# The rows of the maximum turned behind the half block of Q, and the low part of the negated maximum taken by GpSimd

**Trace summary.** How to read it: one execution, slowest core, us unless ns; L and a number is a source line. 1 busy time by engine, 2 the same in 40 slices (tenths; PEclk the granted TensorE clock), 3 DMA queues, 4 the chain that set the end, 5 groups by cost and what they waited for, 6 DMA issues and landing times.

```text
span 1718.8 us, 29337 instructions; the slowest of 8 cores (1712.8 to 1718.8 us)
## 1 busy us (share of the span) xinstructions
PE 1642.9 (96%) x11460; PEld 740.2 (43%) x11460; DVE 987.2 (57%) x1594; ACT 707.7 (41%) x1004; POOL 333.9 (19%) x374
## 2 busy tenths in 40 slices
PE   4899999999999999989799999999999999999997
PEld 2344444444444444444344444444444444444443
DVE  3667888878888878897253524435334253452222
ACT  3455675766666676667221312213123132131211
POOL 2133444444444444444100000000000000000000
PEclk9999999999999999999899999999999999999999
DMA  9612454555645412445642343323334234333102
GB/s 219 122 50 55 81 124 75 93 109 94 119 74 118 75 44 75 115 157 173 220 129 105 110 98 112 109 98 123 74 123 118 79 112 108 112 105 78 50 6 80
DMA packets 131890, 177.20 MB, mean 103 GB/s; under 512 B 68912, under 2 KB 101808, under 8 KB 128944
## 3 DMA queue, kind: packets, MB, share of 16 engines
q1 hardware_dynamic: 126096, 135.48, 26.7%
q0 software_dynamic: 5664, 39.85, 12.4%
HBM read 132.31 MB, written 67.11 MB: 116 GB/s over the span
## 4 chain that ended last, share of the span: by engine, by line
PE 87%; DVE 6%; DMA 2%; issue 2%; ACT 2%; SPq 0%; DVEq 0%; ACTq 0%
PE ps L596 26%; PE ps L576 23%; PE ps L557 12%; PE ps L548 6%; PE ps L451 5%; PE ps L513 5%; PE ps L485 4%; PE ps L496 3%; DMA cl_sb<-ctx 2%; DVE neg_sb L671 1%; PE ps L474 1%; PE ps L528 1%; DVE neg_sb L674 1%; DMA xe_sb<-x 1%; ACT pT_sb L788 1%
## 5 line engine op out<-in xcount | busy, mean ns | idle before, releaser
L576 PE MATMUL ps<-x2T_sb,w_sb 128*128 128x512 bf16 x1952 | 426.0, 381 | 13.5 <-DVE ha_sb L718 10.7
L788 ACT ACTIVATE pT_sb<-ps 128x1024 bf16<-128x1024 f32 x320 | 327.2, 1023 | 213.2 <-PE ps L496 173.8
L866 POOL TENSOR_TENSOR pT_sb<-pT_sb,masks_sb 128x512 bf16<-128x512 bf16 (+1 forms) x320 | 307.7, 962 | 471.0 <-ACT pT_sb L788 470.9
L671 DVE TENSOR_REDUCE neg_sb<-ps 128x2 f32<-128x1024 f32 (+2 forms) x256 | 304.6, 1190 | 84.4 <-PE ps L451 84.1
L576 PEld LDWEIGHTS ps<-x2T_sb,w_sb 128*128 128x128 bf16 x1952 | 191.5, 98 | 246.7 <-DVE ha_sb L718 11.2
L596 PE MATMUL ps<-w2a_sb,hb_sb 128*128 128x512 bf16 x1024 | 226.2, 379 | 0.0
L725 DVE TENSOR_TENSOR f_sb<-ps,b_sb 128x1024 f32<-128x1024 f32 x32 | 39.2, 1224 | 298.8 <-PE ps L596 298.8
L596 PEld LDWEIGHTS ps<-w2a_sb,hb_sb 128*128 128x128 bf16 x1024 | 100.3, 98 | 120.7
L557 PE MATMUL ps<-xnT_sb,wk_sb 128*128 128x512 bf16 (+1 forms) x576 | 143.5, 377 | 6.2 <-ACT kT_sb L800 3.6
L557 PE MATMUL ps<-xnT_sb,wq_sb 128*128 128x512 bf16 (+1 forms) x576 | 135.8, 363 | 9.0 <-DVE v_sb L703 0.8
L548 PE MATMUL ps<-wv_sb,xnT_sb 128*128 128x512 bf16 x544 | 138.9, 380 | 2.0 <-ACT qT_sb L807 0.8
(11 more groups left out here) (80 smaller groups left out, 1401.1 us busy)
## 6 DMA issues: line engine op xcount, KB each, us to landing
x_sb<-x SPq DMA_DIRECT2D x62, 512.0 KB, 5.4
ctx<-cx_sb SPq DMA_DIRECT2D x64, 256.0 KB, 2.7
cl_sb<-ctx SPq DMA_DIRECT2D x32, 512.0 KB, 5.5
x<-x_sb SPq DMA_DIRECT2D x32, 512.0 KB, 3.0
xo_sb<-x SPq DMA_DIRECT2D x32, 512.0 KB, 3.8
o<-f_sb SPq DMA_DIRECT2D x32, 512.0 KB, 2.9
w1b<-w POOLq DMA_DIRECT2D x8, 1024.0 KB, 11.5
w2b<-w POOLq DMA_DIRECT2D x8, 1024.0 KB, 11.3
```

The lines of the kernel that those rows point to most:

```text
L576: mm = pe.matmul(ps_h[n % 4], w1[:, ci * 1024 + e8 * 128:ci * 1024 + e8 * 128 + 128], x2T[:, e8 * 512:e8 * 512 + 512], start=(e8 == 0), st ...
L671: v.reduce_max(nb[:, 2 * p:2 * p + 2], ps_S.rearrange("p (h k) -> p h k", h=2)[:, :, 0:n], axis=AX, negate=True)._wait_ge(s_S, pair_no(u, ...
L788: a.activation(pT[u % 2][:, 1024 * p:1024 * p + 1024], ps_T, ACT.Exp)._wait_ge(s_T, pair_no(u, p)).then_inc(s_ex, 1)
L866: g.tensor_tensor(part, part, mask, op=ALU.mult)._wait_ge(s_ex, pair_no(u, p)).then_inc(s_mk, 1)
```

**Old kernel.**

| | us |
|---|---|
| median of 3 runs | 1720.67 (1718.88 to 1722.21) |
| the profiled execution's own time | 1720.35 |
| its span on the slowest core | 1718.8 (other cores 1712.8 to 1716.6) |
| TensorE matmul busy | 1642.9 (96%) |
| VectorE busy | 987.2 (57%) |
| ScalarE busy | 707.7 (41%) |
| GpSimd busy | 333.9 (19%) |

**Computes.**

```python
def _L0_attn_ref(hidden_states, Wq, bq, Wk, bk, Wv, bv):
    q = split_heads((hidden_states @ Wq.T + bq) * scale)
    k = split_heads(hidden_states @ Wk.T + bk)
    v = split_heads(hidden_states @ Wv.T + bv)
    ctx = _sliding_window_attn(q, k, v, S)      # softmax over |i-j| <= 256
    return ctx.transpose(0, 2, 1, 3).reshape(B, S, E)

def _L0_ffn_ref(hidden_states, W1, b1, W2, b2):
    h = jax.nn.relu(jnp.einsum('bsh,hi->bsi', hidden_states, W1) + b1)
    return jnp.einsum('bsi,ih->bsh', h, W2) + b2

x = L0_attn_hidden_states                       # (4, 8192, 1024) f32
x = x + _layernorm(_L0_attn_ref(_layernorm(x), Wq, bq, Wk, bk, Wv, bv))
x = x + _layernorm(_L0_ffn_ref(_layernorm(x), W1, b1, W2, b2))     # INTER = 4096
```

**Patch.**

- "mT" stands behind the `extra` of its slot, where a half block of Q is, and no longer ahead of it.
- The low part of the negated maximum (a subtraction on 128x8) is taken by GpSimd ahead of its masks of the same slot, and no longer by VectorE.
- The two halves of each block of V of the third group stand in one slot, in eight slots from 27 to 39, and no longer one by one over the slots 26 to 42.
- The loads "ld" of the second feed-forward block begin in slot 311 of attention, with its first tile; from there on each tile's load stands behind the first four steps (PREP[:4]) of the tile ahead of it.
- ScalarE takes the scaled bias `bqs` itself, ahead of the first block of K, and VectorE no longer does.

```diff
--- before.py
+++ after.py
@@ -113,7 +113,6 @@
     for c in range(4, 8):
         parts += kq(0, c) + kq(1, c) + late[len(late) * (c - 4) // 8 * 2:len(late) * (c - 3) // 8 * 2]
     spread(parts, 6, 25)
-    spread(vee(2, 0) + vee(2, 1), 26, 43)
     for i in range(4):
         extra[-6 + i] += [("l0", 8 + i), ("l1", 8 + i)]
         extra[2 * i].append(("ap", 8 + i))
@@ -140,6 +139,9 @@
                 extra[s0 - lead - 9 + 2 * i].append(("ap", t))
                 extra[s0 - lead - 7 + 2 * i].append(("tr", t))
             extra[s0 - lead - 10] += [("rs", BATCH_OF[4 * g]), ("nm", BATCH_OF[4 * g])]
+    whole = vee(2, 0) + vee(2, 1)
+    for i, s in enumerate((27, 29, 30, 32, 34, 35, 37, 39)):
+        extra[s] += whole[2 * i:2 * i + 2]
     for k in range(4):
         s0 = 245 + 14 * k
         extra[s0 - 2].append(("ld", 0, k))
@@ -147,6 +149,7 @@
             extra[s0 + 4 + (3 * i + 1) // 2].append((step, 0, k))
     for i in range(16):
         extra[50 + 11 * i].append(("cast", i % 2 + 1, i // 2))
+    extra[311].append(("ld", 1, 0))
     for s, piece in ((270, 6), (273, 7), (288, 4), (290, 5), (292, 0), (294, 2), (308, 1), (309, 3)):
         extra[s].append(("w1", piece))
     for s, piece in ((303, 0), (304, 2), (322, 1), (322, 3)):
@@ -163,9 +166,9 @@
         u, r = divmod(s - 7, 5)
         if 0 <= u < NU and r < 4:
             order += [("PV", u, 2 * r), ("PV", u, 2 * r + 1)]
+        order += extra[s]
         if s % 5 == 3 and (s + 2) // 5 < NU:
             order.append(("mT", (s + 2) // 5))
-        order += extra[s]
     return order
 
 
@@ -187,10 +190,10 @@
             step_of, m = (i - len(H_EARLY), 5) if s == 0 else (i, 8)
             if s + 1 < NST and step_of >= 0:
                 k, r = divmod(step_of, m)
-                if r == 0:
-                    order.append(("ld", s + 1, k))
                 if r == m // 2:
                     order += [(step, s + 1, k) for step in PREP[:4]]
+                    if k < 3 or s + 2 < NST:
+                        order.append(("ld", s + 1 + (k + 1) // 4, (k + 1) % 4))
                 if r == m - 1:
                     order += [(step, s + 1, k) for step in PREP[4:]]
         if s + 1 < NST:
@@ -656,8 +659,6 @@
                 v.scalar_tensor_tensor(nm[:, i:i + m], mv[:].rearrange("p (i two) -> p i two", two=2)[:, i:i + m, 0],
                                        -1.0, rs[:, i:i + m], op0=ALU.mult, op1=ALU.mult)._wait_ge(
                     s_rs, n + 1).then_inc(s_nm, 1)
-                if n == 1:
-                    v.tensor_scalar_mul(bqs[:], bq[:], 0.125)._wait_ge(s_const, 16 * 5).then_inc(s_set, 1)
             elif kind == "pt" and it[2] == 1:
                 t = it[1]
                 v.tensor_copy(turn_view(t, 1), turn_bank(t, 1).rearrange("p (c t) -> p c t", c=4))._wait_ge(
@@ -679,8 +680,6 @@
                     view = mh[u % 2][:].rearrange("p (q h c) -> p q h c", q=4, h=2)
                     both = nb[:, 16:24].rearrange("p (q h) -> p q h", h=2)
                     v.tensor_copy(view[:, :, :, 0], both)._wait_ge(s_neg, u + 1).then_inc(s_mh, 1)
-                    v.scalar_tensor_tensor(view[:, :, :, 1], both, 1.0, view[:, :, :, 0], op0=ALU.mult,
-                                           op1=ALU.subtract)._wait_ge(s_mh, 2 * u + 1).then_inc(s_mh, 1)
             elif kind == "PV" and it[2] % 4 == 3:
                 u, hd = it[1], it[2] // 4
                 n = 2 * u + hd
@@ -792,7 +791,8 @@
                 g, c = name[1], name[2]
                 out = ps_J[use[name] % 2]
                 if name == ("k", 0, 0):
-                    a.wait_ge(s_const, 16 * 5)
+                    a.activation(bqs[:], bq[:], ACT.Copy, scale=0.125)._wait_ge(s_const, 16 * 5).then_inc(s_set, 1)
+                if name == ("q", 0, 0):
                     a.wait_ge(s_set, 6)
                 if name[0] == "k":
                     t0, m = tiles_of(g)[0], 128 * len(tiles_of(g))
@@ -858,6 +858,12 @@
                    ("q", 6, 7), ("q", 7, 7)]
         w2_free = {0: 59, 2: 59, 1: 63, 3: 63}
         for it in order:
+            if it[0] == "S" and it[2] == 4:
+                u = it[1]
+                both = neg[:, 24 * (u % 2) + 16:24 * (u % 2) + 24].rearrange("p (q h) -> p q h", h=2)
+                view = mh[u % 2][:].rearrange("p (q h c) -> p q h c", q=4, h=2)
+                g.tensor_tensor(view[:, :, :, 1], both, view[:, :, :, 0], op=ALU.subtract)._wait_ge(
+                    s_mh, 2 * u + 1).then_inc(s_mh, 1)
             if it[0] == "T":
                 u, p = it[1], it[2]
                 a, b, m = MASKED[p]
```

**Effect.** Run time went down by 1.5%.

The changed kernel takes 1694.55 us (median), the kernel before 1720.12: a ratio of 0.9846, 95% interval 0.9827 to 0.9866, about 25.6 us faster. The forecast was 1706.

A forecast was written before the change was run, and what follows sets the result against it. TensorE was taken as the bound nearly everywhere, with only its idle time to win: 1720.7 - 9.5 (loads) - 4 (last quad) - 2 (rest of attention) + 1 (banks), about 1706 us, range 1698 to 1715.

The forecast's parts named there:

- The loads: Change from attention to feed-forward: issuing the first ctx load 14 slots ahead wins 9.5 of 13.6 us.
- some 5 more beside the weight loads: Second feed-forward tile's ctx load: 7.9 us, or some 5 more beside weight loads, landing between 846 and 851.
- VectorE in the end of attention: Last quad of attention: low part moved to GpSimd frees some 9 us of VectorE, winning 4 us of TensorE.
- The rest of attention: Attention outside its last quad: 2 us won, as the half block ahead of the turn gives it more slack.
- only its idle time can be won: Whole kernel: TensorE is the bound nearly everywhere, so only its idle time can be won.
- The order and the banks: Reordered banks may take back about 1 us; the half block ahead of the turn gives it more slack.
- The way to the other side: Turn in 64 units: low part behind GpSimd's mask, 34 us of TensorE lost, near 1740 us; slower 0.06.

**Why the prediction was right in its direction and wrong in its size.**

**The main cause.** The kernel became 25.6 us faster where 14.7 were forecast, and the difference lies in attention. In the kernel before, VectorE took the low part of the negated maximum while GpSimd was masking, and ended it only when the mask ended: 1056 ns as a median for 128x8 elements, 196 ns where no mask had begun. TensorE's turn of the maximum waited for it in most units (250 of 256 between units 16 and 48, over the 8 cores). That wait alone was only 0.13 us (0.160 from PV to the turn, where 0.029 is what it takes), but while it lasted TensorE's sequencer lost its head start, and the five semaphore waits of the half block of Q behind the turn, 0.106 us each and hidden otherwise, came out for 0.30 us more. Together that is 0.43 us in each such unit, and the median unit fell from 11.54 to 11.10 us when the low part alone went to GpSimd. With that one part on the kernel before, it took 1695.73 and 1696.99 us in place of 1719.0: 23 us, nearly as much as the whole change. With the five waits left out of the kernel before, and all else as it was, it took 1709.66, a ratio of 0.994 (0.9922 to 0.9957): 10 us.

**The loads: right.** I forecast 9.5 us won of the 13.6 that a late load of ctx cost behind attention, with some 4 us of stall left. From the first matmul of the hidden layer to the first of W2 the time fell by 10.2 us, with stalls of 1.63 and 2.14 left. With the loads alone put back, the kernel took 1706.59 us, a stall of 10.1 us returned, and the hidden layer took 48.5 us in place of 39.2. For the "some 5 more beside the weight loads" in the working of that term no row stood; the second tile's load took 11.8 us from the queue to VectorE (822.23 to 834.05), between the 7.9 and 12.9 assumed.

**VectorE in the end of attention: right.** I forecast 4 us there, from 9 us of VectorE's time in a full stretch. With the low part alone back on VectorE, the last two quads lost 5.4 us, and the kernel took 1703.58.

**The rest of attention: the step that failed.** I counted 2 us, on the premise that "only its idle time can be won", idle time being what the profile shows of TensorE. From 300 to 680 us of the kernel before that was 6 us of 380. The 33 units in it lost 14 us at the turn (33 times 0.43, an estimate), of which 4.3 stood as idle between the turn and Q, and the rest as busy: a matmul of 512 columns has a record of 379 ns and the next one starts after 216, so a gap of up to 163 ns between them vanishes; behind the short ones of PV, with records of 193 ns and starts 29 apart, the 0.13 us ahead of the turn vanished in the same way. The page of the profile says that ends are modelled. The Trainium skill, on the page Perfetto Trace Analysis, section Tensor Engine Instruction (MATMUL, LD_WEIGHTS), says that the end reported for a TensorE instruction is computed from its size and an SBUF delay, and not observed. The trace fits that, with 379 against 216; the true end no run here shows. Between units 16 and 48 alone, 11.7 us were won in the changed kernel, where I had counted 2 for all of attention ahead of its end.

**The order and the banks: too small, and the slack was misjudged.** I forecast 1 us lost to reordered PSUM banks, and a gain from more slack for the turn behind the half block of Q. With the turn alone put back ahead of Q, the kernel took 1688.49 us, 6 us less than the changed one: attention ended 7.9 us earlier, 5.7 of them won by unit 8. Behind Q the projections of V waited 3.9 us for banks that Q had just filled, with the turn ahead 0.8. Moving the turn does cure the steady stretch also (11.26 us a unit with the low part on VectorE), since Q, with its waits, then stands right behind PV; but with the low part early nothing was left to cure (11.10 us as a median unit with either order). Of the other 2.2 us of its cost, 1.0 is one unit of the steady stretch (12.23 us against 11.19 with the turn ahead) and 0.8 stand in the last two quads; why is open.

**The way to the other side: did not happen.** I feared that the low part, behind a mask on GpSimd, comes late at the turn in each unit and the kernel ends near 1740 us. It took 233 ns as a median, ahead of the mask, and in 512 turns over the cores the turn never started within 0.08 us of its end. With the turn back ahead of Q it did so in 16 of 512.

The sum of what was measured: -22.7 in attention without the turn's move, +7.9 with it, -10.2 in the hidden layer, which is the 25 us; the forecast had -5 in attention, and -9.5. So the direction was right by two terms that held; the size was missed by a third that was put at almost nothing.

**What to carry to other kernels.**

Where an engine is "96% busy", look at starts and not at busy shares: take the time from one matmul's start to the next at each handover and ask which are longer than the work. Where a matmul starts a few hundredths of a microsecond after one small operation in unit after unit, that operation may set the pace, however little idle time the page shows; here, with it moved out of the way, 23 us of 1719 went. A wait costs more than its length if the instructions behind it carry waits of their own: leave out those that an earlier instruction of the same engine has already made (10 us here), and keep what a short matmul waits for well ahead of it.

**What the runs showed of the hardware.**

In the kernel before, a VectorE operation with two inputs in SBUF stood still for as long as a GpSimd mask that had begun before it: on the profiled core 57 of 64 low parts took 1.05 to 1.07 us and ended with the mask, within 0.06 us, and the 7 others, ahead of which no mask had begun, took 0.20. A VectorE operation with one input in SBUF did not: the aggregate of the statistics (BATCH_NORM_AGGREGATE, 128x2) took 0.208 us in 168 cases that began inside a mask and in the 104 others, over the 8 cores. The cast ahead of the low part took 0.18 to 0.19 us in all 64, but says nothing of this, for each began before its mask. It goes the other way too: in the changed kernel one of the 64 low parts on GpSimd began inside a VectorE operation with two inputs of 1024 columns in SBUF, took 1.20 us, and ended 0.09 us after it, on every core the same one.

The Trainium skill says this on the page SBUF — State Buffer, section SBUF: two separate sides: VectorE and GpSimd share a pair of ports as an exclusive lock, which concerns VectorE's operations with two SBUF inputs too (against a GpSimd operation that reads SBUF), and whichever starts first holds it for its whole instruction. The trace agrees, in 57 of 64 one way and in that one case the other way.

A wait on a semaphore that stands as an instruction of its own cost TensorE's sequencer 0.106 us from one to the next, even where it had been met long before. Five of them in a row cost nothing where the sequencer came to them under the matmuls of T and PV, and 0.30 us behind a turn that had waited (0.359 us from the turn to Q, 0.056 with the five left out).
